# The value products of the last attention unit, moved from VectorE to GpSimd

**Profile.** How to read it: one execution, slowest core, us unless ns; L and a number is a source line. 1 busy time by engine, 2 the same in 40 slices (tenths; PEclk the granted TensorE clock), 3 DMA queues, 4 the chain that set the end, 5 groups by cost and what they waited for, 6 DMA issues and landing times.

```text
span 375.8 us, 5557 instructions
## 1 busy us (share of the span) xinstructions
PE 289.7 (77%) x1908; PEld 249.1 (66%) x1908; DVE 344.3 (92%) x495; ACT 176.3 (47%) x392; POOL 246.8 (66%) x279
## 2 busy tenths in 40 slices
PE   0858539366955599698997999999997999999920
PEld 0846439365854588697986688877967777679400
DVE  5968999999998999999999799999999999998394
ACT  3559265745463061512123557566484466562031
POOL 2099986685300777777778787777777437777562
PEclk9968758696987699899999999999998999899865
DMA  7499998000000111111111973244242221119875
GB/s 191 103 221 243 291 299 252 2 0 0 0 3 0 44 51 58 50 58 50 56 53 44 282 189 113 72 128 143 73 127 65 70 79 51 42 51 320 275 189 167
DMA packets 62091, 42.32 MB, mean 113 GB/s; under 512 B 5674, under 2 KB 58735, under 8 KB 62063
## 3 DMA queue, kind: packets, MB, share of 16 engines
q1 hardware_dynamic: 57454, 32.45, 32.5%
q0 software_dynamic: 4608, 9.51, 7.5%
HBM read 18.65 MB, written 23.30 MB: 112 GB/s over the span
## 4 chain that ended last, share of the span: by engine, by line
DVE 44%; PE 21%; POOL 14%; issue 7%; SPq 4%; ACT 4%; DMA 3%; ACTq 0%; DVEq 0%; POOLq 0%
DVE prod L343 9%; POOL prod L1412 7%; PE banks L1042 7%; PE banks L1024 5%; DVE score L513 4%; DVE prod L335 4%; DVE score L676 4%; POOL slot_rows L1446 3%; PE banks L1010 3%; PE banks L1001 2%; POOL last_rows L1484 2%; POOL qkv_h L335 2%; DVE score L663 2%; DVE qkv_h L538 2%; SPq L360 2%
## 5 line engine op out<-in xcount | busy, mean ns | idle before, releaser
L1484 POOL DMA_INDIRECT expert_rows<-flat,to_at x70 | 70.3, 1004 | 32.2 <-issue 18.2
L1446 POOL DMA_INDIRECT slot_rows<-rows_all,scatter_at x64 | 61.5, 961 | 44.5 <-DVE scatter_at L650 25.3
L343 DVE TENSOR_TENSOR prod<-score,banks 128x2048 f32<-128x2048 f32 x28 | 61.9, 2266 | 0.0
L1042 PE MATMUL banks<-c_identf,prod 128*128 128x128 f32 x448 | 53.5, 283 | 4.4 <-DVE prod L343 4.4
L1042 PEld LDWEIGHTS banks<-c_identf,prod 128*128 128x128 f32 x448 | 52.4, 148 | 4.9 <-DVE prod L343 4.9
L1412 POOL TENSOR_TENSOR prod<-rows_all,block_kv 128x64 f32<-128x64 f32 (+3 forms) x64 | 48.4, 798 | 7.7 <-DVE score L513 7.7
L1001 PE MATMUL banks<-flat 128*128 128x512 f32 (+1 forms) x96 | 37.6, 533 | 5.4 <-ACT flat L1315 2.9
L1010 PE MATMUL banks<-flat 128*128 128x128 f32 x320 | 37.0, 275 | 0.0
L1010 PEld LDWEIGHTS banks<-flat 128*128 128x128 f32 x320 | 36.8, 192 | 0.3
L1001 PEld LDWEIGHTS banks<-flat 128*128 128x128 f32 x96 | 17.1, 189 | 24.5 <-issue 13.2
L897 PE MATMUL banks<-wx,qkv_h 128*128 128x128 f32 x192 | 26.8, 296 | 5.5 <-DVE xn_all L554 3.9
(11 more groups left out here) (218 smaller groups left out, 611.3 us busy)
## 6 DMA issues: line engine op xcount, KB each, us to landing
slot_rows<-prod SPq DMA_DIRECT2D x20, 264.0 KB, 6.4
flat<-slot_rows SPq DMA_DIRECT2D x16, 264.0 KB, 3.3
expert_rows<-prod SPq DMA_DIRECT2D x8, 512.0 KB, 6.1
xn_all<-in_x SPq DMA_DIRECT2D x4, 512.0 KB, 4.8
last_rows<-prod SPq DMA_DIRECT2D x4, 512.0 KB, 6.9
flat<-in_w SPq DMA_DIRECT2D x16, 128.0 KB, 2.2
qkv_h<-expert_rows SPq DMA_DIRECT2D x4, 512.0 KB, 7.7
prod<-expert_rows SPq DMA_DIRECT2D x4, 512.0 KB, 9.4
```

The lines of the kernel that those rows point to most:

```text
L343: return eng.tensor_tensor(value_pair(a // 2)[:, a % 2, :].rearrange("p (g h d) -> p g h d", g=H, h=H), p.rearrange("p h g -> p g h").unsq ...
L1042: i = M.matmul(head_bank(s, p)[:, a * P:(a + 1) * P], value_pair(p)[:, a % 2, g * D:(g + 1) * D], C["identf"][:], is_transpose=True, start ...
L1446: Q.indirect_dma_start(slots_d, bass.IndirectOffsetOnAxis(ap=scatter_at[:, k, n:n + 1], axis=0), z2x[:, h, s, part], None, element_offset= ...
L1484: Q.indirect_dma_start(expert_d if e < E - 1 else last_d, bass.IndirectOffsetOnAxis(ap=to_at[:, e % 3, a:a + 1], axis=0), ye[:, e % 2, a, ...
```

**Timings so far.**

- median of 3 runs: 376.05 us (375.87 to 378.14)
- the profiled execution's own time: 377.62 us
- its span: 375.8 us
- VectorE busy: 344.3 us, 92%
- TensorE matmul busy: 289.7 us, 77%
- GpSimd busy: 246.8 us, 66%
- ScalarE busy: 176.3 us, 47%
- mean granted clock of TensorE: 0.887

**Task.**

```python
x = L0_attn_x                                   # (8, 512, 128)
xn = _layernorm(x)
s = attention over 16 heads of 8, for each row  # the other branch
# the branch of the change: 8 steps, 512 positions, 4 kv groups of 4 heads, head size 8
scores = einsum('bgqsd,bgtd->bgqst', qb, kb) * scale
scores = where(causal, scores, min)
attn = softmax(scores)
ao = einsum('bgqst,bgtd->bgqsd', attn, vb)
h1 = xn + ao @ proj_weight.T
logits = layer_norm(h1) @ router_weight         # top 2 of 8 experts, capacity 1280
...                                             # gelu(xt @ w1) @ w2, gathered back
out = x + s * silu(h1 + moe_out)
```

**Modification.** Unit 7 joins the units whose value products GpSimd makes. VectorE returns from `values_of_unit(7)` after it has made the shares; GpSimd makes the eight products after those of unit 6, reading the values from SBUF. All waits on the two counts of products follow from the same tuple.

```diff
-POOL_UNITS = (4, 5, 6)
+POOL_UNITS = (4, 5, 6, 7)
```

**Estimate beforehand.** VectorE was taken to bound the kernel, its chain leading to the scatter index; of 2.92 us taken off, 2.5 become a wait on TensorE, so 376.05 - 0.4 = 375.6 us, range 374.7 to 376.6.

**Effect.** New time over old: 1.0067, so slower.

The changed kernel takes 379.47 us, median of 20 runs, against 376.89 us for the kernel before, median of 20 runs. The ratio is 1.0067 with a 95% interval of 1.0048 to 1.0085: slower by 1.8 to 3.2 us. The profiled execution has a span of 377.9 us, against 375.8 us before.

What follows compares the result with a forecast made beforehand.

Steps and rivals of the forecast that it cites:

- I expect no contention: VectorE's statistics beside GpSimd's unit 7 products: no slowing, since they took 1.63 us with GpSimd busy and idle; nothing added.
- the saved products are lost to a wait on TensorE: VectorE before block 2's residual: of 2.92 us saved, 2.5 become a wait for TensorE's projections, about 0.4 us is left.
- nothing there moves: TensorE's block 2 transposes, started at 90.27 on a ScalarE copy, and the projections behind them, ending at 97.89: unchanged.
- The slack of block 3: Block 3's projections on TensorE: ready near 106, VectorE asks for them at 108.1, so 2 us of slack are left.
- My way to the other side: GpSimd's products half slower beside the router's small operations, VectorE waits about 1 us for block 3: 376.7 us; no separate chance.

**Why the prediction was wrong.**

The forecast was 375.6 us, 0.4 us under the kernel before, with a range up to 376.6; the measured 379.47 us, at a ratio of 1.0067, is slower and outside. It is within the 1% to which I gave a chance of 0.96, but on the other side of zero.

**The main cause.** The products that moved to GpSimd hold up VectorE. Five VectorE operations on 24 elements (two sums and a difference of two SBUF tensors of statistics, then a multiply by a constant and a square) fell beside the last GpSimd products, and took 0.33 to 0.71 us each in place of 0.18 to 0.20. Each ended 0.03 to 0.07 us behind the end of a product. They stand on the chain to the index by which GpSimd scatters the rows, and lengthened it by 1.64 us in the profile of the changed kernel. With the same products added to GpSimd in the kernel before, and nothing taken from VectorE, the kernel was slower by a ratio of 1.0052 (1.0030 to 1.0074) and the index 1.56 us later. With unit 7's products all but left out of GpSimd in the changed kernel, the ratio was 0.9990 (0.9964 to 1.0015).

**The step that failed: "I expect no contention".** The sum gave this term nothing, and it measured 1.64 us in the first profile of the changed kernel (1.94 in the second, 1.51 with the products added to the kernel before). I had compared VectorE's batch-norm statistics, 1.63 us with GpSimd busy and with it idle. That is true, and stayed true after the change (1.64 us). But this instruction reads one SBUF tensor, and I took it to stand for all of them. The trace of the kernel before held the counter-example, in the scaling of the logits, which multiplies two SBUF tensors, once for each block:

```profile
70.47 0.75 DVE L551 TENSOR_TENSOR flat<-block_kv,mom 128x64 f32<-128x64 f32 x1
...
86.69 0.32 DVE L551 TENSOR_TENSOR flat<-block_kv,mom 128x64 f32<-128x64 f32 x1
...
96.95 0.53 DVE L551 TENSOR_TENSOR flat<-block_kv,mom 128x64 f32<-128x64 f32 x1
```

These are three of its four instances, from VectorE's timeline; the fourth, at 108.39 with GpSimd idle, took 0.22 us. The first ended at 71.22, and the GpSimd instruction that it met was this:

```profile
70.42 0.72 POOL L1412 TENSOR_TENSOR prod<-rows_all,block_kv 128x256 f32<-128x256 f32 x1
```

It ended at 71.14. A spread of 0.22 to 0.75 us for one line and one shape was the sign to follow. The Trainium skill, "SBUF — State Buffer", section "Who interferes with whom", says that a VectorE instruction with two SBUF inputs contends with a GpSimd instruction that reads SBUF, that with one input and outside the two-port modes it does not, and that a reduction never does on this chip. The traces agree: with two of the sums rewritten as reductions these took 0.22 and 0.21 us beside running products, while the subtraction between them took 0.55. The same section of the Trainium skill says that `tensor_scalar` can enter a two-port mode, if its operands allow it, and can then contend. The traces agree: the multiply by a constant, which is one, was held too, 0.33 to 0.45 us in place of 0.18.

**The step that held: the saved products are lost to a wait on TensorE.** I had 2.92 us off VectorE, 2.5 of it turned into a wait for the projections of block 2, and 0.4 us left. In the run with unit 7's products all but left out of GpSimd, the wait was 2.57 us and the index 0.44 us sooner.

**The size of that step was less sure than I wrote.** In the profile of the changed kernel the waits were 2.87 + 0.38 = 3.25 us, and VectorE reached the statistics 0.34 us later, counted from L530, not sooner. The transposes in front of the projections took 6.24 us there, at a granted clock that stayed at 0.50 (1.2 GHz) about 2 us longer; over six profiles of the kernels of this study they took 5.52 to 6.24 us. The kernel before had about 0.4 us of slack behind them (the last add started about 98.3, the projections ended at 97.89), and the changed one has none. I had written that "nothing there moves": the instructions did not, but their time varies from one execution to the next. This is a smaller term: in another profile of the changed kernel the transposes took 5.70 us, VectorE was 0.20 us early at the statistics, and the index was still 1.73 us late.

**The slack of block 3 held.** GpSimd ended unit 7 at 103.63 (I said 103.3), the projections of block 3 ended at 104.85 + 2.09 = 106.94 (I said near 106), and VectorE asked for them at 110.90, without a wait. My way to the other side (GpSimd's products half slower, VectorE waiting for block 3) didn't occur: GpSimd's sixteen products of units 6 and 7 ran in 11.18 us, twice the 5.58 of unit 6 alone before. The one that suffered was the other engine.

**What is left open.** Counted from the shares of unit 7 (L530) to the index, the four profiles with the full products on GpSimd show 1.5 to 2.0 us more, and the times of the changed kernel are 1.8 to 3.2 us and 1.9 to 3.8 us longer in two comparisons. These overlap, but the middle of both lies higher, at about 2.5 and 2.9 us. What follows the index took 251.9 to 254.0 us over six profiles, 253.9 in the kernel before and 253.7 and 251.9 in the two of the changed one, so nothing there shows an addition, but with one profile of the kernel before, a few tenths of a us can't be ruled out. Both profiles of the changed kernel also stood 0.4 us behind at L530, where the change has not acted yet; the four others agree there within 0.05 us, two variants of the changed kernel among them. That looks like chance, but isn't shown to be.

**What to carry to other kernels.**

Before work moves to GpSimd, list what VectorE runs beside it, and sort that by operands: here whatever read two SBUF tensors, and the multiply by a constant, waited for the GpSimd product then running, even with 24 elements, unless it met the boundary between two products. Small dependent operations are the worst neighbours, since each can meet a new product: the six of the statistics, which took 0.98 us from the first to what follows them, took 2.62. And price what is taken off an engine only up to its next wait: of 2.92 us, 0.4 were to be had in the trace.

**What the runs showed of the hardware.**

The held VectorE operations show no idle time in the profile; the wait is inside their duration, and those of 24 and 64 elements end 0.03 to 0.08 us behind the end of a GpSimd instruction. Between two products that follow one another without a gap, one VectorE operation gets in as a rule, and once two did (with the products added to the kernel before, the multiply by a constant and the square ended 0.03 and 0.12 us behind the same product). GpSimd's products are hardly lengthened (0.80, 0.68, 0.55 us for those of 320, 256 and 192 elements, against 0.80, 0.67, 0.55 in the kernel before). An operation that reads one of its two operands from PSUM was not held: the three residual adds took 1.34 us with the added products running beside them, and 1.35 us with GpSimd idle (block 3 in the kernel before).
